# Two attention layers whose feed-forward runs by tiles of 128 tokens, with its norm taken on token rows

**Trace summary.** One profiled execution on the slowest core, in us unless ns is written; L12 is line 12 of the kernel. 1 busy time (PEld: TensorE's weight loads), 2 busy tenths in 40 slices (PEclk: granted clock), 3 DMA queues, 4 the chain that ended last, 5 costly groups with the idle time before them and its releaser, 6 DMA issues. The chain is left out here.

```text
span 440.6 us, 15274 instructions; the slowest of 8 cores (434.1 to 440.6 us)
## 1 busy us (share of the span) xinstructions
PE 371.6 (84%) x6607; PEld 280.1 (64%) x6607; DVE 275.4 (63%) x549; ACT 173.1 (39%) x336; POOL 158.0 (36%) x215
## 2 busy tenths in 40 slices
PE   2769889899899998998979899999856868866866
PEld 2346868678687786886868776475435645444654
DVE  4337776977868878698696533255873356872342
ACT  4433536244453354633622321142434434514531
POOL 1317756984564654636655310000320001400010
PEclk9979999999999999999997997999977889857766
DMA  7883000000000000000000000000000000000000
GB/s 180 238 257 104 4 3 4 2 3 4 3 4 4 4 3 3 5 3 3 4 4 3 3 1 1 1 1 0 0 1 0 1 0 2 1 1 0 1 0 18
DMA packets 8086, 9.69 MB, mean 22 GB/s; under 512 B 1066, under 2 KB 6612, under 8 KB 8020
## 3 DMA queue, kind: packets, MB, share of 16 engines
q1 hardware_dynamic: 8020, 8.73, 7.1%
HBM read 8.53 MB, written 0.20 MB: 20 GB/s over the span
## 5 line engine op out<-in xcount | busy, mean ns | idle before, releaser
L477 PE MATMUL b_wk<-b_td,b_em 64*64 64x64 f32 x1280 | 46.5, 222 | 6.5 <-DVE b_em L897 5.8
L477 PEld LDWEIGHTS b_wk<-b_td,b_em 64*64 64x64 f32 x1280 | 41.8, 137 | 9.7 <-DVE b_em L897 7.7
L724 ACT ACTIVATE b_us<-b_xo 64x128 f32<-64x128 f32 x64 | 17.4, 272 | 77.7 <-PE b_xo L420 76.9
L1848 POOL TENSOR_TENSOR d_qx<-d_qx,d_qc 128x1024 f32<-128x1024 f32 x6 | 14.2, 2360 | 83.7 <-DVE d_qx L1726 83.7
L1154 POOL TENSOR_TENSOR b_kr<-b_kr,b_tot 128x256 f32<-128x256 f32 x40 | 30.4, 761 | 25.8 <-PE b_lv L462 25.6
L462 PE MATMUL b_lv<-b_kq,b_kr 64*64 64x64 f32 x1536 | 36.9, 227 | 3.1 <-issue 2.2
L494 PE MATMUL b_wk<-b_ysb,b_tT 64*64 64x64 f32 x1024 | 39.0, 223 | 0.3 <-ACT b_ysb L728 0.2
L728 ACT ACTIVATE b_ysb<-b_wk 128x512 f32<-128x512 f32 x40 | 23.8, 594 | 38.7 <-PE b_wk L477 38.1
L1140 POOL TENSOR_TENSOR b_mt<-b_mt,b_em 128x192 f32<-128x192 f32 x48 | 32.8, 683 | 14.9 <-ACT b_em L737 12.5
L494 PEld LDWEIGHTS b_wk<-b_ysb,b_tT 64*64 64x64 f32 x1024 | 35.0, 137 | 1.5 <-ACT b_ysb L728 1.1
L462 PEld LDWEIGHTS b_lv<-b_kq,b_kr 64*64 64x64 f32 x1536 | 30.6, 137 | 7.8 <-issue 3.8
(11 more groups left out here) (244 smaller groups left out, 859.4 us busy)
## 6 DMA issues: line engine op xcount, KB each, us to landing
w_wqkv<-in_wqkv_dram SPq DMA_DIRECT2D x2, 768.0 KB
w_ff<-in_ff_w_dram SPq DMA_DIRECT2D x3, 256.0 KB, 4.2
w_w<-in_w_dram SPq DMA_DIRECT2D x2, 341.0 KB
w_wv<-in_v_w_dram SPq DMA_DIRECT2D x1, 512.0 KB, 5.3
w_wo<-in_out_w_dram SPq DMA_DIRECT2D x1, 512.0 KB, 10.6
w_awo<-in_wo_dram SPq DMA_DIRECT2D x2, 256.0 KB
w_wqka<-in_k_w_dram SPq DMA_DIRECT2D x1, 448.0 KB, 6.6
w_wqka<-in_q_w_dram SPq DMA_DIRECT2D x1, 448.0 KB, 7.9
```

What stands on the lines that cost most here:

```text
L477: mm = nc.tensor.matmul(wk[r, h, cols(c)], em[r, e_slot(l, h), cols(c)], td[b % 2][r, h, cols(c)], start=True, stop=True)
```

**Starting point.**

- time, median of 3: 443.81 us (443.02 to 444.8)
- profiled execution: 442.44 us, span 440.6 us
- busy TensorE / VectorE / ScalarE / GpSimd: 371.6 / 275.4 / 173.1 / 158.0 us
- mean granted TensorE clock of the cores: 0.910 to 0.941
- stages C and D: from about 286 us to the end

**Computes.**

```python
x = x + attention_block(layernorm(x))          # gated delta rule, 16 heads; its own feed-forward at the end
x = x + ffn_block(layernorm(x))                # two layers, as below

for l in range(2):
    h = shift_token(x)                         # channels 64..127 come from the token before
    q, k, v = split(h @ wqkv[l])               # 8 heads of 64
    q, k = rotary(l2norm(q) * qs[l], l2norm(k) * ks[l])
    o = local_attention(q, k, v)               # windows of 64 queries, 128 keys
    x = x + o @ wo[l]
    h = shift_token(x)
    h = (h - mean(h)) / sqrt(var(h) + 1e-5) * lg[l] + lb[l]
    a, g = split(h @ w1[l] + b1[l])            # 128 -> 2 * 341
    x = x + (a * gelu(g)) @ w2[l] + b2[l]
```

**Change tried.** The layers' feed-forward goes by three tiles of 128 tokens. The output projection is computed twice: once with tokens on partitions, with the residual and the shift by one token as further products into the same bank (project_h), and once into a bank that gathers the new x, to which the last product is added too (project_x; with tokens on partitions in the last layer). The norm uses bn_stats, bn_aggr, Ln and Exp, and its result is turned on TensorE. Inverse roots in stages C and D are Exp(-0.5 Ln). Table loads are written by hand, seven filler products a layer stand in TensorE's list, and all lists are written out for interleaved tiles.

```diff
             def read_a(b):
+                if b:
+                    nc.scalar.preload_act_table_set("sigmoid_and_others")
                 act.wait_ge(a_mm.sem, a_mm.at(0, b))
                 act.wait_ge(kq_up.sem, kq_up.at(0, b - 1, 1))
                 act.wait_ge(tot_up.sem, tot_up.at(0, b - 1, 1))
                 nc.scalar.activation(al[:, :], a_bank(b)[:, :], ACT.Sigmoid, bias=ab[:, b:b + 1]).then_inc(alpha_done.sem, 1)
             def read_ssq(b):
+                nc.scalar.preload_act_table_set("sqrt_and_others")
...
     def scalar(act):
+        nc.scalar.preload_act_table_set("natural_log_exp_and_others")
         nc.scalar.activation(sq, y1, ACT.Square).then_inc(sq_ms.sem, 1)
         for g, t in enumerate(GROUPS):
             act.wait_ge(ms_mm.sem, g + 1)
-            nc.scalar.activation(sd[:, t], mean_square(g), ACT.Sqrt, bias=keep["rms_eps"][:, :]).then_inc(sd_ms.sem, 1)
+            nc.scalar.activation(sd[:, t], mean_square(g), ACT.Ln, bias=keep["rms_eps"][:, :]).then_inc(sd_ms.sem, 1)
+            act.wait_ge(sd_ms.sem, g + 1)
+            nc.scalar.activation(rs[:, t], sd[:, t], ACT.Exp, scale=-0.5).then_inc(r_ms.sem, 1)
...
+        token_rows = lambda c: pb[:, 2 * c, 0:D]
+        turned_rows = lambda c: pb[:, 2 * c, D:2 * D]
+        x_new = lambda c: pb[:, (7, 7, 6)[c], tile(c)]
+        hid_g = lambda c, m: pb[:, 2 * c, tile(m)]
+        hid_a = lambda c, m: pb[:, 2 * c + 1, tile(m)]
+        residual = (keep["xnT"][:, 0, LEAD - 1:], x1)
...
+                def project_h(layer, c):
                     wo, = weights(layer, "wo")
-                    pe.wait_ge(oT_copy.sem, at(oT_copy, layer, (2, 3)[g]))
-                    for m in range(AP2):
-                        mm = nc.tensor.matmul(wo_out(g), wo[:, m, :], oT[:, m, GROUPS[g]], start=(m == 0), stop=(m == AP2 - 1))
-                    mm.then_inc(wo_mm.sem, 1)
-                def subtract_mean(layer, g):
-                    pe.wait_ge(hf_done.sem, at(hf_done, layer, 2 * g + 2))
-                    nc.tensor.matmul(centred(g), centre[:, :], hf[:, GROUPS[g]], start=True, stop=True).then_inc(centre_mm.sem, 1)
-                def mean_square(layer, g):
-                    pe.wait_ge(sq_var.sem, at(sq_var, layer, g + 1))
-                    nc.tensor.matmul(variance(g), mean_w[:, :], sq1[:, GROUPS[g]], start=True, stop=True).then_inc(var_mm.sem, 1)
-                def hidden(layer, g, half):
+                    x = residual[layer]
+                    pe.wait_ge(x_done.sem, at(x_done, layer, c + 1))
+                    pe.wait_ge(oT_copy.sem, at(oT_copy, layer, c + 1))
+                    for back, cols in enumerate((slice(0, DK), slice(DK, D))):
+                        rows = slice(c * C + 1 - back, (c + 1) * C + 1 - back)
+                        nc.tensor.matmul(token_rows(c)[:, cols], x[:, rows], ident[:, cols], start=True, stop=False)
+                        for m in range(AP2):
+                            mm = nc.tensor.matmul(token_rows(c)[:, cols], oT[:, m, rows], wo[:, m, cols], start=False, stop=(m == AP2 - 1))
+                    mm.then_inc(h_mm.sem, 1)
+                def start_x(layer):
+                    pe.wait_ge(v_copy.sem, at(v_copy, layer))
+                    if layer + 1 < LAYERS:
+                        pe.wait_ge(x_done.sem, at(x_done, layer))
+                        nc.tensor.matmul(pb[:, 7, 0:2 * C], ident[:, :], residual[layer][:, 1:2 * C + 1], start=True, stop=False, skip_group_check=True)
+                        nc.tensor.matmul(x_new(2), ident[:, :], residual[layer][:, 2 * C + 1:TF + 1], start=True, stop=False, skip_group_check=True)
+                    else:
+                        nc.tensor.matmul(pb[:, 7, 0:2 * C], ident[:, :], zero[:, :], start=True, stop=False, skip_group_check=True)
+                        nc.tensor.matmul(x_new(2), ident[:, :], zero[:, 0:C], start=True, stop=False, skip_group_check=True)
+                def project_x(layer, c):
+                    wo, = weights(layer, "wo")
+                    x, cols = residual[layer], slice(c * C + 1, (c + 1) * C + 1)
+                    if layer + 1 < LAYERS:
+                        for m in range(AP2):
+                            nc.tensor.matmul(x_new(c), wo[:, m, :], oT[:, m, cols], start=False, stop=False, skip_group_check=True)
+                    else:
+                        pe.wait_ge(skip_sum.sem, 1)
+                        nc.tensor.matmul(x_new(c), x[:, cols], ident[:, :], start=False, stop=False, skip_group_check=True)
+                        nc.tensor.matmul(x_new(c), x1s[:, tile(c)], ident[:, :], start=False, stop=False, skip_group_check=True)
+                        for m in range(AP2):
+                            nc.tensor.matmul(x_new(c), oT[:, m, cols], wo[:, m, :], start=False, stop=False, skip_group_check=True)
+                def keep_busy(layer):
+                    nc.tensor.matmul(pb[:, 7, 2 * C:], ident[:, :], keep["hT"][:, 0, 0:2 * C], start=False, stop=False, skip_group_check=True)
+                def turn_h(layer, c):
+                    pe.wait_ge(normed.sem, at(normed, layer, c + 1))
+                    nc.tensor.transpose(turned_rows(c), xh[:, c, :], ident[:, :]).then_inc(hT_mm.sem, 1)
...
+                def last_product(layer, c):
                     w2, = weights(layer, "w2")
+                    if c == 1:
+                        if layer + 1 < LAYERS:
+                            pe.wait_ge(x_done.sem, at(x_done, layer + 1, 1))
+                        else:
+                            pe.wait_ge(out_copy.sem, 1)
                     for m in range(3):
-                        pe.wait_ge(mid.sem, at(mid, layer, 3 * g + m + 1))
-                        mm = nc.tensor.matmul(w2_out(g), w2[0:HM[m], m, :], hm[0:HM[m], m, GROUPS[g]], start=(m == 0), stop=(m == 2))
+                        pe.wait_ge(mid.sem, at(mid, layer, 3 * c + m + 1))
+                        rows, cols = w2[0:HM[m], m, :], hm[0:HM[m], m, tile(c)]
+                        if layer + 1 < LAYERS:
+                            mm = nc.tensor.matmul(x_new(c), rows, cols, start=False, stop=(m == 2), skip_group_check=True)
+                        else:
+                            mm = nc.tensor.matmul(x_new(c), cols, rows, start=False, stop=(m == 2), skip_group_check=True)
                     mm.then_inc(w2_mm.sem, 1)
...
+                turn(0, 0)
+                score(0, 0)
+                start_x(0)
+                keep_busy(0)
+                keep_busy(0)
+                keep_busy(0)
+                keep_busy(0)
+                turn(0, 1)
+                keep_busy(0)
+                score(0, 1)
+                turn(0, 2)
+                keep_busy(0)
+                keep_busy(0)
+                turn_p(0, 0)
+                score(0, 2)
+                mix(0, 0)
+                turn_p(0, 1)
+                turn_o(0, 0)
+                mix(0, 1)
+                turn_p(0, 2)
+                project_h(0, 0)
+                turn_o(0, 1)
+                project_x(0, 0)
+                mix(0, 2)
+                turn_h(0, 0)
+                project_h(0, 1)
+                hidden(0, 0, 1)
+                hidden(0, 0, 0)
+                turn_o(0, 2)
+                turn_h(0, 1)
+                project_x(0, 1)
+                hidden(0, 1, 1)
+                hidden(0, 1, 0)
+                project_h(0, 2)
+                project_x(0, 2)
+                turn_h(0, 2)
+                hidden(0, 2, 1)
+                hidden(0, 2, 0)
+                last_product(0, 0)
+                project_qk(1, 0)
+                last_product(0, 1)
+                last_product(0, 2)
+                project_qk(1, 1)
+                project_qk(1, 2)
...
                 def root(layer, c):
-                    act.wait_ge(q_sum.sem, at(q_sum, layer, c + 1))
-                    nc.scalar.activation(nrm[:, c, :], ssq[:, c, :], ACT.Sqrt).then_inc(norm_sqrt.sem, 1)
+                    act.wait_ge(norm_steps.sem, at(norm_steps, layer, c + 1))
+                    nc.scalar.activation(nrm[:, c, :], nmx[:, c, :], ACT.Ln).then_inc(norm_sqrt.sem, 1)
+                    act.wait_ge(norm_sqrt.sem, at(norm_sqrt, layer, c + 1))
+                    nc.scalar.activation(rn[:, c, :], nrm[:, c, :], ACT.Exp, scale=-0.5).then_inc(norm_done.sem, 1)
...
+                def root_h(layer, c):
+                    act.wait_ge(var_done.sem, at(var_done, layer, c + 1))
+                    nc.scalar.activation(ln_var[:, c:c + 1], mv[:, c, 1:2], ACT.Ln, bias=keep["ln_eps"][:, :]).then_inc(log_var.sem, 1)
+                    act.wait_ge(log_var.sem, at(log_var, layer, c + 1))
+                    nc.scalar.activation(rs[:, c:c + 1], ln_var[:, c:c + 1], ACT.Exp, scale=-0.5).then_inc(r_var.sem, 1)
+                def scale_h(layer, c):
+                    lg, lb = weights(layer, "lg", "lb")
+                    act.wait_ge(hT_mm.sem, at(hT_mm, layer, c + 1))
```

(258 more changed lines are left out.)

182 lines of the change are left out of this document (43 added, 139 removed).

**Effect.** New time over old: 0.969, so faster.

The changed kernel takes 430.49 us (median of 4 runs, 429.45 to 430.72) against 443.92 us for the kernel before: a ratio of 0.969, 95% interval 0.966 to 0.9719. The forecast was 432.0 us.

A forecast was written before the change was run, and what follows sets the result against it. The prediction took the two layers from 301 us on as bound by chained waits between TensorE, VectorE and ScalarE, no engine alone; 2 * 1.5 + 3 - 1 + 5 + 2 = 12 us gave 432.0 us, range 425.0 to 438.5.

The forecast's parts named there:

- Nothing from the stages before the layers: Before the layers: TensorE busy nearly throughout, so early table loads give almost nothing; shorter roots end before seven fillers (6.01 us).
- Scores, 1.5 us a layer: Scores: table load of 1.28 us and third tile's copies (about 1.1 us) leave, against two 0.43 us fillers; 1.5 us a layer.
- Clock, 2 us: Layers: granted clock of 0.65 between 380 and 400 us should rise with fillers and shorter waits, gaining 2 us.
- Feed-forward by tiles, 3 and 5 us gained: Feed-forwards: layer 0's 18.3 us falls to 15 to 15.5, 3 us less; layer 1's 22.8 us loses 5 us.
- The forecast's counter-case: Layers: doubled output projection and fillers, some 7 us a layer, fall on the chain without clock gain; 448 us (slower: 0.08).
- The rotation for layer 1, which waits for the third tile's sum, gives back 1 us: Between the layers: VectorE's rotation for the next layer now waits for the third tile's sum, losing about 1 us.

**Why the time was forecast well and its parts were not.**

**The cause of the outcome.** The two layers, from the last of the large fillers ahead of them to the last copy of the result, fell from 126.6 to 112.9 us (median of the cores), and the kernel by 3.1%. What did it is the fillers together with a ScalarE chain freed of a table load and of a late exponential: these cut TensorE's waits and kept its granted clock at 1.00 on six cores (0.97 on two), where on the slowest core before it had been 0.63 to 0.91 in the scores and feed-forwards. The changed kernel without its fillers has a ratio of 0.982 (0.976 to 0.9881) to the kernel before, with the load and the late exponential put back one of 0.9928 (0.9885 to 0.997), and as it stands one of 0.969 (0.966 to 0.9719). With all of the change but the feed-forward by tiles, the ratio is 0.959 (0.9531 to 0.9649), and the layers take 105.3 us in the one execution profiled, the shortest of six. So the tiles, the change's largest part, cost time: about 4 us by the ratios. The roots by Ln and Exp, which replace VectorE's reciprocals, were in that kernel too. By the chain they save 1.3 us a layer there (0.42 us in place of 1.76 us); no run takes them out alone.

**Nothing from the stages before the layers: held for the early loads, missed by 1.0 us for the block just ahead of the layers.** The early table loads alone gave a ratio of 1.0036 (0.9991 to 1.0081). In the block's own feed-forward, the forecast was that seven large fillers hide the shorter roots. But the block takes 22.6 us on every core instead of 21.6 us. By the trace, the cause is the table load of 1.28 us that now stands at its head, where the kernel before starts with the square at once; no run took it out alone.

**Scores, 1.5 us a layer: mis-sized.** The table load of 1.28 us and the copies of 1.1 us that leave the chain, less two fillers of 0.87 us, were seen rightly, but that was not all. With the load and the order of before put back, the kernel lost 10.1 us in the layers, 5 us a layer. In layer 0 of one core, 2.8 us of that is chain, since the exponential itself, 1.06 us, leaves the chain too. Another 1.8 us is that behind the longer wait TensorE runs at half speed, so that eight turns took 1.82 instead of 0.87 us and the mask's products 1.89 instead of 1.02 us.

**Clock, 2 us: mis-sized.** The same fillers in the kernel before, nothing else changed, shortened the layers by 9.1 us on the median core and gave a ratio of 0.9887 (0.9801 to 0.9974), 5 us of the time, which the slowest core sets. Taken out of the changed kernel, they cost 4.7 us in the layers. The two numbers differ because the rest of the change also holds part of the clock: without fillers it is 0.93 to 0.94 over the layers, where the kernel before has 0.78 to 0.89. So the gains do not add. The Trainium skill, "TensorE: Matmul & The Clock Gate", Part 1, gives two states of TensorE's clock gate, 1.2 and 2.4 GHz, set by how busy the engine has been. The trace agrees: products of one form take 1.89 or 1.02 us, nearly a factor of two, and the long ones come right behind a wait.

**Feed-forward by tiles, 3 and 5 us gained: the failed step.** The stretches did shrink, by 3.6 and 6.5 us, close to the forecast, so the two traces alone seem to confirm it. But 2.7 and 5.6 us of that are there without the tiles, by the full clock and the missing reciprocal, and with the clock full in both kernels the tiles take only 0.9 us off each. The reasoning that the norm of the first tiles hides behind other tiles' products was right; what it left out is where those products go. The projection computed twice, with the residual as products and the turns of the norm, makes TensorE 95.8 us busy in the layers instead of 82.6 us (both with fillers, both at full clock). A part of it, the first tile's projection, stands in the list between the second and the third tile's product with v, and this makes the scores 2.4 and 2.8 us longer. The forecast's counter-case, that some 7 us a layer of doubled projection and fillers fall on the chain with no gain in clock (448 us), was true in this part of the chain alone: the clock did rise.

**The rotation for layer 1, which waits for the third tile's sum, gives back 1 us: right in the wait, wrong in size.** In the changed kernel the square of layer 1's projection does wait for this rotation, and comes 8.37 us after the projection's start instead of 3.84 us without tiles; the stretch is 4.6 us longer. A second order is nearly as long: ScalarE's list has the third tile's carry and a table load of 1.28 us ahead of the square, and the load ended 1.03 us before it. Moving the rotation ahead of the sums therefore did not shorten the layers (113.0 against 112.9 us on cores at full clock), and the clock was lower on six cores (ratio 0.9828, 0.979 to 0.9867); why those six, stays open. That ScalarE's order holds the square then is read from the trace; moving the carry and the load was not tried.

The sum of 12 us (443.8 less 12 is 431.8, given as 432.0) met 13.4 us by luck: the scores and the clock, forecast at 5 us together, were worth far more, and the tiles with the rotation, forecast at 7 us, less than nothing.

**Table loads.** The Trainium skill, "ScalarE: Activation LUTs", section "Table sets: the hidden batching unit", says that one set holds both ln and exp. The trace agrees: in the changed kernel no load stands between the Ln and the Exp of the roots, nor before the exponentials of the scores, where the kernel before loads for 1.28 us in each layer.

**What to carry to other kernels.**

Where several engines hand work round, price a removed wait twice: by its length in the chain, and by what TensorE's products behind it cost at half speed; read the second from the windows' clock and from one form of product at both durations. Test a restructuring at equal clock, by adding only the fillers to the old kernel and by taking only the restructured part out of the new one: here two traces side by side credited the tiles with a gain that belonged mostly to the clock. Where two waits end within a microsecond of each other, expect nothing from removing one: the square of layer 1 was held by VectorE's list and by ScalarE's. Work moved off one stretch is not gone until the stretch that received it has been measured, and in a fixed list of steps each engine's neighbours count, ScalarE's too.

**What the runs showed of the hardware that was not expected.**

With the table load and the late exponential put back, a wait in layer 0 that had held two fillers (0.87 us together) was 2.8 us longer, and the next 3.7 us of TensorE's work ran at half speed; on one of the eight cores the same wait left it at full speed. Which core keeps the clock differs between cores that run the same list: with VectorE's rotation moved ahead of the sums, two cores kept 1.00 and took 113.0 us in the layers, two were at 0.93 and took 119.6 us. So a schedule that only just holds the clock pays on the slowest of eight cores: the changed kernel, at 1.00 on six cores and 0.97 on two, takes 112.9 to 115.6 us in the layers, and the shorter one without tiles, at 0.95 to 1.00, 104.4 to 109.2 us.
